# Another assignment of matrix rows to partitions and tiles in a two-layer graph kernel on one core

## What was changed

Row i of the matrix is given to another tile and partition. Before, partition q of a quadrant held, in tile t, row 64q + t (plus 2048 for each next quarter of rows); now it holds row 4q + 128(t // 4) + t % 4. Columns of a word block are thus 32 adjacent words, so the transposes read their source with step one instead of every 16th word. `x` comes as 16 loads of 256 KB in pieces of 2 KB, half of them issued by ScalarE ahead of the weights, and `out` goes in four stores a group, one for each quadrant. ScalarE no longer waits for the transposed `w1` before it splits x; it converts the first tile in four quarters, each as its load lands, and copies `w1` afterwards. VectorE computes the norm of `w1` inside the first tile's step, and the four `extremes` of x in tiles 1, 3, 5 and 7 instead of two each in tiles 0 and 1.

```diff
-    x_blocks = x.rearrange("(p n) f -> p n f", n=NBLK)
-    out_groups = out.rearrange("(p g c) f -> g p c f", g=GROUPS, c=GROUP)
+    x_quarters = x.rearrange("(a s b w c) f -> s a w b (c f)", a=NQ, s=QUARTERS, b=NB // QUARTERS, w=QUAD, c=BYTES)
+    out_groups = out.rearrange("(a g w c) f -> g a w c f", a=NQ, w=QUAD, c=BYTES)
...
             for s in range(QUARTERS):
-                blk = slice(QBLK * s, QBLK * (s + 1))
-                sp.dma_start(x_all[:, blk, :], x_blocks[:, blk, :]).then_inc(s_x[s], 16)
+                for a in (0, 1):
+                    sp.dma_start(x_all[QUAD * a:QUAD * (a + 1), QBLK * s:QBLK * (s + 1), :]
+                                 .rearrange("p (b c) f -> p b (c f)", c=BYTES), x_quarters[s, a]).then_inc(s_x[s], 16)
...
-                sp.dma_start(out_groups[loads[j]], y_out[:, j % 4, :, :]).then_inc(s_outst[j % 4], 16)
+                for a in range(NQ):
+                    sp.dma_start(out_groups[loads[j], a], y_out[QUAD * a:QUAD * (a + 1), j % 4, :, :])\
+                        .then_inc(s_outst[j % 4], 16)
...
         def _(act):
+            for s in range(QUARTERS):
+                for a in (2, 3):
+                    act.dma_start(x_all[QUAD * a:QUAD * (a + 1), QBLK * s:QBLK * (s + 1), :]
+                                  .rearrange("p (b c) f -> p b (c f)", c=BYTES), x_quarters[s, a]).then_inc(s_x[s], 16)
...
-            act.wait_ge(s_w1T, 1)
-            act.activation(w1T[:, 0:F + 1], ps_small[:, 0:F + 1], ACT.Copy).then_inc(s_w1Tc, 1)
...
-            convert(0, 0)
-            convert(0, 1)
+            for r in range(NQ):
+                act.wait_ge(s_first[r], 16)
+                act.activation(edges[:, r // 2, r % 2, :], adj_in[:, r // 2, r % 2, :], ACT.Copy, saturate=False)\
+                    .then_inc(s_conv if r % 2 else s_convr, 1)
+            act.wait_ge(s_w1T, 1)
+            act.activation(w1T[:, 0:F + 1], ps_small[:, 0:F + 1], ACT.Copy).then_inc(s_w1Tc, 1)
...
-                src = edges[:, half, :, :].bitcast(u32).rearrange("p r (w b) -> p r b w", b=NB)
+                src = edges[:, half, :, :].bitcast(u32).rearrange("p r (b w) -> p r b w", b=NB)
                 dst = edgesT[:, t % 2, :].rearrange("p (b r i) -> p r b i", b=NB, r=NQ)
                 dve.transpose(dst[:, 2 * half], src[:, 0])
+                if t == 0:
+                    dve.wait_ge(s_conv, half + 1)
...
-                if t < 2:
-                    extremes(2 * t)
-                    extremes(2 * t + 1)
+                if t == 0:
+                    w_norm()
+                if t in (1, 3, 5, 7):
+                    extremes(t // 2)
...
-                          channel_multiplier=NQ * NBLK).then_inc(s_chunk, 1)
+                          channel_multiplier=NQ * BYTES).then_inc(s_chunk, 1)
...
-                    first_row = JQ * (2 * half + r) + t
+                    first_row = JQ * (2 * half + r) + P * (t // GROUP) + t % GROUP
```

More of the change, by code:

```diff
@@ L198, in bass_two_graph_layers @@
         s_chunk = sem("chunk_numbers_made")
+        s_first = [sem(f"first_tile_landed{r}") for r in range(NQ)]
+        s_convr = sem("first_quarter_converted")
         s_conv = sem("half_converted")
@@ L336, in weighted_at @@
             return exponents_at(g) + 1
-        ALL_STORED = [16 * sum(1 for j in range(GROUPS - 1) if j % 4 == s) for s in range(4)]
+        ALL_STORED = [16 * NQ * sum(1 for j in range(GROUPS - 1) if j % 4 == s) for s in range(4)]
         @block.sync
@@ L394, in _ @@
             sp.wait_ge(s_out, TILES - 1)
-            sp.dma_start(out_groups[loads[j], :, 0:GROUP - 1, :], y_out[:, j % 4, 0:GROUP - 1, :]).then_inc(s_outl, 16)
+            for a in range(NQ):
+                sp.dma_start(out_groups[loads[j], a, :, 0:GROUP - 1, :],
+                             y_out[QUAD * a:QUAD * (a + 1), j % 4, 0:GROUP - 1, :]).then_inc(s_outl, 16)
             sp.wait_ge(s_out, TILES)
-            sp.dma_start(out_groups[loads[j], :, GROUP - 1, :], y_out[:, j % 4, GROUP - 1, :]).then_inc(s_outl, 16)
+            for a in (0, 1):
+                sp.dma_start(out_groups[loads[j], a, :, GROUP - 1, :],
+                             y_out[QUAD * a:QUAD * (a + 1), j % 4, GROUP - 1, :]).then_inc(s_outl, 16)
             for s in range(4):
                 sp.wait_ge(s_outst[s], ALL_STORED[s])
-            sp.wait_ge(s_outl, 16 * 2)
+            sp.wait_ge(s_outl, 16 * 2 * NQ)
             sp.wait_ge(s_flag, 1)
@@ L433, in _ @@
                 blk = slice(QBLK * s, QBLK * (s + 1))
-                act.wait_ge(s_x[s], 16)
+                act.wait_ge(s_x[s], 16 * NQ)
                 act.activation(parts0[:, blk, 0:F], x_all[:, blk, :], ACT.Copy, scale=XSCALE).then_inc(s_hi0, 1)
@@ L438, in convert @@
                 n = 2 * t + half
-                act.wait_ge(s_adj[n % SLOTS], 16 * 2 * (n // SLOTS + 1))
+                act.wait_ge(s_adj[n % SLOTS], 16 * 2 * (n // SLOTS + (1 if n % SLOTS > 1 else 0)))
                 wait(act, s_trh, n - 1)
@@ L508, in _ @@
                     .then_inc(s_std1, 1)
+            act.wait_ge(s_out, TILES)
+            for a in (2, 3):
+                act.dma_start(out_groups[loads[GROUPS - 1], a, :, GROUP - 1, :],
+                              y_out[QUAD * a:QUAD * (a + 1), (GROUPS - 1) % 4, GROUP - 1, :]).then_inc(s_outl, 16)
             act.wait_ge(s_flag, 1)
@@ L707, in _ @@
             dve.memset(stray[:, :], 0)
[L708 to L711, removed]
             dve.wait_ge(s_fill, 1)
@@ L717, in _, with w_norm @@
                                          ALU.mult, ALU.subtract).then_inc(s_lo0, 1)
+            def w_norm():
+                dve.wait_ge(s_const, 16 * 4)
+                dve.tensor_tensor(z[:, 0, :], w1_sb[:, :], w1_sb[:, :], ALU.mult).then_inc(s_norm, 1)
+                dve.wait_ge(s_norm, 1)
+                dve.tensor_reduce(gate[:, 6:7], z[:, 0, :], AX.X, ALU.add).then_inc(s_norm, 1)
             def transpose_half(t, half):
-                dve.wait_ge(s_conv, 2 * t + half + 1)
+                if t == 0:
+                    dve.wait_ge(s_convr, half + 1)
+                else:
+                    dve.wait_ge(s_conv, 2 * t + half + 1)
                 wait(dve, s_agg, t - 1)
@@ L771, in residual @@
                 dve.wait_ge(s_xb, t + 1)
+                if t == 0:
+                    dve.wait_ge(s_norm, 2)
                 wait(dve, s_x1, t)
@@ L958, in rows_out @@
                 if c == 0:
-                    wait(dve, s_outst[j % 4], 16 * (j // 4))
+                    wait(dve, s_outst[j % 4], 16 * NQ * (j // 4))
                 dve.tensor_scalar(y_out[:, j % 4, c, :], z[:, u % 2, :], mean_var[:, u % 2, 0:1],
@@ L1112, in load_half @@
                 for r in range(2):
-                    first_row = JQ * (2 * half + r) + t
+                    first_row = JQ * (2 * half + r) + P * (t // GROUP) + t % GROUP
                     pool.indirect_dma_start(adj_in[:, n % SLOTS, r, :], None, adj_chunks,
                                             bass.IndirectOffsetOnAxis(chunk[:, 0:1], 0),
-                                            element_offset=first_row * N).then_inc(s_adj[n % SLOTS], 16)
-            pool.wait_ge(s_x[1], 16)
+                                            element_offset=first_row * N)\
+                        .then_inc(s_first[2 * half + r] if t == 0 else s_adj[n % SLOTS], 16)
+            pool.wait_ge(s_x[1], 16 * NQ)
             for n in range(SLOTS):
@@ L1122, in _ @@
             for s in range(QUARTERS):
-                pool.wait_ge(s_x[s], 16)
+                pool.wait_ge(s_x[s], 16 * NQ)
             add_bias(0)
```

## The program it belongs to

```python
a   = adj.astype(x.dtype)
deg = a.sum(axis=1, keepdims=True)
x1  = layernorm(x + concat([a @ x / deg, x], axis=1) @ W0 + b0)
h   = x1 @ W1.T
e   = (h @ a1)[:, None] + (h @ a2)[None, :]
e   = where(adj == 0, -inf, e)
out = layernorm(x1 + softmax(e, axis=1) @ h)
```

## The kernel as it stood

| what | value |
|---|---|
| median of 3 runs | 1117.22 us |
| lowest, highest | 1111.28, 1124.44 us |
| profiled execution, its own time | 1119.09 us |
| its span | 1117.3 us |
| busy: PE, DVE, ACT, POOL | 1012.9, 808.2, 601.4, 303.9 us |
| DMA, 0 to 15 us | share 0.83, 314 GB/s |
| DMA, 50 to 100 us | share 0.92, 355 GB/s; PE busy 38.87 us |
| DMA, whole span | 305.36 MB, mean 273 GB/s |

### Its profile

The page is one execution under the profiler, slowest core; times in us unless marked ns, Lnnn a source line. Parts: engine busy times, 40 slices in busy tenths (PEclk is TensorE's granted clock), DMA queues, the critical chain, the costliest instruction groups (busy, mean ns, idle before and its releaser), DMA issues.

```text
span 1117.3 us, 21994 instructions
## 1 busy us (share of the span) xinstructions
PE 1012.9 (91%) x8777; PEld 874.9 (78%) x8777; DVE 808.2 (72%) x1722; ACT 601.4 (54%) x531; POOL 303.9 (27%) x333
## 2 busy tenths in 40 slices
PE   0677878888889899999999999999999999999997
PEld 0466766777678787888888888888888888888886
DVE  2988888988798797887877676666645555665664
ACT  3757678777787677768676666666623110000000
POOL 2433443434444343443333333333200000000000
PEclk9989989999899999999999999999999999999999
DMA  9989999999999999999999989888702022211110
GB/s 326 378 339 389 378 378 388 370 366 389 363 377 373 358 370 372 377 353 353 354 368 355 343 328 348 307 324 308 275 19 103 11 82 81 81 68 36 59 51 31
DMA packets 49050, 305.36 MB, mean 273 GB/s; under 512 B 5552, under 2 KB 6832, under 8 KB 14896
## 3 DMA queue, kind: packets, MB, share of 16 engines
q0 software_dynamic: 36864, 268.45, 64.8%
q1 hardware_dynamic: 11376, 35.19, 8.8%
q10 hardware_dynamic: 704, 0.26, 0.1%
HBM read 286.29 MB, written 17.59 MB: 272 GB/s over the span
## 4 chain that ended last, share of the span: by engine, by line
PE 68%; DMA 14%; ACT 8%; DVE 6%; issue 3%; POOL 1%; ACTq 0%; DVEq 0%
PE ps_agg L313 41%; PE ps_part L313 20%; DMA adj_in<-in_adj_dram,chunk 13%; ACT edges L441 6%; PE ps_y L313 4%; DVE edgesT L727 2%; DMA bias<-in_L_gnn_bias_dram 1%; POOL adj_in L1114 1%; PE ps_y L571 1%; PE ps_y L570 1%; DVE x_big L841 1%; DVE edgesT L726 1%; ACT parts L435 1%; PE ps_h L578 1%; DVE stray L736 0%
## 5 line engine op out<-in xcount | busy, mean ns | idle before, releaser
L313 PE MATMUL ps_agg<-parts,edgesT 128*128 128x257 f16 (+1 forms) x5312 | 629.9, 279 | 66.1 <-DVE edgesT L727 66.1
L313 PEld LDWEIGHTS ps_agg<-parts,edgesT 128*128 128x128 fp8e4 x5312 | 526.9, 100 | 158.4 <-DVE edgesT L727 74.5
L441 ACT ACTIVATE edges<-adj_in 128x4096 fp8e4<-128x4096 int32 x128 | 462.5, 3615 | 54.0 <-DMA adj_in<-in_adj_dram,chunk 54.0
L1114 POOL DMA_INDIRECT adj_in<-in_adj_dram,chunk x256 | 261.5, 1022 | 486.5 <-ACT edges L441 437.7
L313 PE MATMUL ps_part<-parts,edgesT 128*128 128x258 f16 x1664 | 194.7, 273 | 0.0
L313 PEld LDWEIGHTS ps_part<-parts,edgesT 128*128 128x128 fp8e4 x1664 | 162.8, 98 | 22.6
L736 DVE SCALAR_TENSOR_TENSOR stray<-edgesT,stray 128x1024 uint32<-128x1024 uint32 x128 | 156.0, 1219 | 0.5
L726 DVE STREAM_TRANSPOSE edgesT<-edges 128x512 uint32<-128x512 uint32 x128 | 133.7, 1045 | 16.7 <-ACT edges L441 16.7
L727 DVE STREAM_TRANSPOSE edgesT<-edges 128x512 uint32<-128x512 uint32 x128 | 129.9, 1015 | 0.0
L507 ACT ACTIVATE std<-mean_var,eps 128x1 f32<-128x1 f32 x64 | 18.9, 295 | 204.0 <-DVE mean_var L947 204.0
L447 ACT ACTIVATE catT<-ps_catT 128x256 f32<-128x256 f32 x64 | 24.5, 383 | 161.7 <-PE ps_catT L560 161.6
(11 more groups left out here) (99 smaller groups left out, 689.3 us busy)
## 6 DMA issues: line engine op xcount, KB each, us to landing
x_all<-in_x_dram SPq DMA_DIRECT2D x4, 1024.0 KB, 8.7
adj_in<-in_adj_dram,chunk POOLq DMA_INDIRECT x256, 10.2
out_dram<-edges SPq DMA_DIRECT2D x15, 256.0 KB, 4.9
partial_sums<-partial SPq DMA_DIRECT2D x13, 258.0 KB, 8.7
adj_in<-partial_sums SPq DMA_DIRECT2D x13, 258.0 KB, 6.0
packed_adj<-packed SPq DMA_DIRECT2D x3, 1024.0 KB, 8.2
adj_in<-packed_adj SPq DMA_DIRECT2D x2, 1024.0 KB, 6.5
packed<-packed_adj SPq DMA_DIRECT2D x1, 1024.0 KB, 8.4
```

The lines of the kernel that those rows point to most:

```text
L313: done = eng.matmul(bank[:, 0:cols], rows[:, n // BYTES, n % BYTES, :], moving[:, n, :], start=(n == first), stop=(n == last))
L441: act.activation(edges[:, half, :, :], adj_in[:, n % SLOTS, :, :], ACT.Copy, scale=2.0 if t % GROUP == GROUP - 1 else 1.0, saturate=False) ...
L1114: pool.indirect_dma_start(adj_in[:, n % SLOTS, r, :], None, adj_chunks, bass.IndirectOffsetOnAxis(chunk[:, 0:1], 0), element_offset=first_ ...
```

## On the chip

Run time went down by 4.1%.

The changed kernel takes 1073.20 us (median of 4 runs, 1071.95 to 1073.98) against 1118.78 us before (1111.28 to 1124.44): a ratio of 0.9593, 95% interval 0.9545 to 0.9642. It is 45.6 us faster; 1100 us was forecast, with 1080 to 1117 us as the range. In all comparisons here a ratio and its interval leave out the slow runs of a kernel (over 1.5% above its fastest) while the medians and ranges hold all runs, so a ratio isn't the quotient of two medians.

What follows compares the result with a forecast made beforehand. DMA was taken to bound the kernel from 100 to 500 us, TensorE from then on. Start 6 us plus stream 12, less 1 for stores and tail, made about 17 us: 1100 us, range 1080 to 1117.

Steps and rivals of the forecast that it cites:

- the small rise allowed to the rate of the loads: Matrix stream, 100 to 500 us: DMA rate rises from 379 and 367 to about 385 GB/s, saving 3 and 9 us.
- The rival: Matrix loads: rows 128 KB apart served 5% slower, adding 20 us, ending near 1131 us; slower was given 0.10.
- the faster side: Matrix loads: neighbouring rows could as well be served faster than rows 2 MB apart; no size given.
- The other case it named: Stream: if the transposes don't speed up, about 1109 us is left; no chance of its own given.
- 6 less 1 from 1117: 6 us gained at the start, less 1 us for output stores and tail, without the stream's 12 us.
- The start: Before 100 us: first product some 8 us earlier, but only idle DMA time comes back, 5 to 8 us.
- The spread-out reductions: First tiles: x's two reductions in tile 0, 4.4 us on the chain, and two in tile 1 are spread.
- The transposes: Stream: 512 words take about 0.55 us instead of 1.05, so VectorE loses 2 us a tile.
- the cap: Stream: DMA limits what shorter transposes gain, to about 385 GB/s.
- The output by quadrants and the tail: End of kernel: stores of the output by quadrants and the tail cost under 1 us, off the path.

## Review

### Why the prediction was wrong

The direction was right and the size was not: 17 us were forecast and 45.6 us measured. The step that failed is the small rise allowed to the rate of the loads.

**The main cause: the spacing of the rows in a load.** In the old kernel the 32 rows that a quadrant reads in one load lie 64 rows, exactly 2 MB, apart; in the new one 4 rows, 128 KB. With the DMA engines busy all the time in both, the loads, nearly all of them of the matrix, came at 379 GB/s before and 413 GB/s after, from 100 to 300 us. The new row numbers alone, put into the old kernel, brought it to 1095.9 us, a ratio of 0.969 (0.961 to 0.977), and the loads no longer held the stream up: ScalarE waited for them 6.2 us in all, against 54.0 in the old kernel. The new kernel with the old row numbers fell back to 365 GB/s and 1123.5 us, a ratio to the old kernel of 0.997 (0.991 to 1.003): without them the rest of the change is worth nothing that could be measured. With the rows 63 apart (1.97 MB) the new kernel kept 413 GB/s and 1074.2 us. So it is the distance of 2 MB, not a long distance as such, that slowed the loads; 128 KB, a power of two as well, did no harm. Why that distance is slow no run shows, and distances between 128 KB and 1.97 MB were not tried. The Trainium skill, DMA: Bandwidth & Descriptors, section "Latency and other measured facts", has a row on it: copies of 128 partitions between tensors in the chip's memory run slower when the pitch of their rows is a large power of two, at 2 MiB 164 GB/s against 207 at 512 KiB, and at 4 MiB a padding by 4 KiB brings the full rate back; it names the collision of memory channels as an inference. By that row the old spacing was the suspect, and the loads into the core here agree in direction, with a smaller loss (379 against 413 GB/s).

**How much is the rows' own.** The new rows alone are worth 3.1% on the chip where they were tried, some 35 us of 1118.8; set against 1118.8 us from the other chip, their 1095.9 us is 23 us less. So the rest of the change, on top of the new rows, is worth 11 to 23 us, and no run on one chip narrows that down.

**The step that failed: "I allow the stream a rise from 379 and 367 to about 385 GB/s".** The prediction took the old rate at a DMA share of 1.00 as nearly the engines' ceiling and allowed a rise of a few GB/s, worth 12 us over 400 us. A share of 1.00 says that packets were under way all the time, not that they moved as fast as they can: at that share the runs show 358, 365, 379, 413 and 421 GB/s. At 413 and 398 GB/s, the same bytes as before take 184 us instead of 200 and again 184 instead of 200, some 32 us where 12 were put. That is an estimate; with the 10 us of the first 100 us (below) it comes to 42, near the 45.6 measured. In the traces TensorE's idle time between 100 and 500 us fell by 22.4 us (45.7 to 23.3), and its higher granted clock (0.99 instead of 0.94 from 100 to 300 us) shortened its busy time; over the whole span the two give 30.4 and 14.6 us, together the 45.0 us by which the span fell.

**The rival had the right suspect and the wrong sign.** The prediction named the new row distance as the strongest way to a slower kernel, 20 us, and gave the faster side one short sentence and no microseconds. The effect was there, in the other direction. The other case it named, transposes that don't speed up, was given 1109 us; its own terms, 6 less 1 from 1117, make 1112. With only the transposes left strided the new kernel took 1092.7 us, since the rows brought most of the gain.

**The start.** The first product was expected 8 us earlier; it started at 30.3 us instead of 35.9, 5.6 us earlier. The last of the four loads of the first tile set it: its conversion began at 27.6 us, when the load had landed. GpSimd issued that load only at 19.2 us, against 12.9 before: the four issues took 1.8 to 2.8 us each instead of 0.9 to 1.1, which the prediction did not have. By 100 us the new kernel had moved about 39.5 MB and the old one 35.3 MB (rates times lengths of the windows), 10 us at 421 GB/s where 5 to 8 us were forecast. From 0 to 100 us the DMA share was 0.93 before and is 1.00 now, so about 7 us of that is idle time won back, as the prediction had it, and the rest the rate. On the same chip, the new kernel with strided transposes (1092.7 us) and the old one with the new rows (1095.9 us) differ in the start, the loads of x and the stores of the output alone: all that, with the moved reductions, is worth about 3 us there. With the old rows and the short transposes the same parts make 1123.5 us out of 1137.4, 14 us, but those two scatter by 18 and 20 us from run to run, and how much of it is the start stays open. The spread-out reductions were not tried by themselves.

**The transposes.** They got shorter as expected, though to 0.70 us and not 0.55. What they are worth depends on the rows. With the old rows nothing: 1137.4 us with the short transposes alone, against 1136.4, ratio 1.001, since ScalarE then waited for loads (122.4 us in all). With the new rows it is up to 20 us: the new kernel takes 1072.7 us, and 1092.7 us with strided transposes, where VectorE was busy 178 of 200 us and ScalarE waited for loads only 10.9 us. These two ran on different chips, and the kernel before differed between the same two chips by 19 us (1117.4 and 1136.4), so the runs don't show the size. The traces speak for most of the 20 us: with the new rows the loads came at 421 GB/s from 30 to 50 us on both chips, so those loads were not slower there, and TensorE waited for transposes 24.1 us from 100 to 300 us with the stride and 16.5 without. So the shorter transposes need the new rows, as far as the runs go, while the new rows gain 3% without them: the loads were the first limit, and TensorE and VectorE together the next one, close behind. The prediction had the cap right, that shorter transposes are held back by the loads, but didn't see that the same change lifted the cap. On the shorter transposes, the Trainium skill, SBUF — State Buffer, says in the section "Door 1: The DMA port swizzle" that successive accesses within one 16-byte line run at full rate and each new line costs extra; a step of 64 bytes against one of 4 is such a case, and the trace agrees in direction, 1.05 against 0.70 us.

**The output by quadrants and the tail.** From the last reciprocal of the closing norm to the end of the span it takes 5.9 us now (1066.4 to 1072.3) and took 4.7 us (1112.6 to 1117.3): 1.2 us more, where under 1 us was put.

### What to carry to other kernels

A DMA share of 1.00 is no ceiling: before the rate is taken as a bound, look at the addresses that run side by side in one load, and where they lie an exact large power of two apart, ask for the price of another spacing (here 2 MB against 128 KB or 1.97 MB, 379 against 413 GB/s). Where two limits are nearly level, price a change that lifts both as one thing: here the new rows alone gave 3%, the shorter transposes alone 0%, and the whole 4%. And when the sign of an effect is not known, give both sides a time.

### What was not expected of the hardware

How steady the kernel is went with the spacing too. All kernels whose load rows lie 128 KB or 1.97 MB apart kept within 6 us over their runs (1071.3 to 1074.7 us for the two that had the short transposes as well), while those at 2 MB, with 10 to 19 runs each instead of 4, spread over 18 to 56 us in one comparison (the kernel before 1118.1 to 1173.9 us, with the transposes alone 1124.2 to 1144.5 us). The kernel before spread over 13 us with 4 runs as well. Why, no run shows.

A DMA rate below the ceiling was cause in some runs and effect in others, at nearly the same number: 379 GB/s before and 381 GB/s with strided transposes in the new kernel. What told them apart was ScalarE's wait for loads, 54.0 us against 10.9 us.
